# Turning y for the output projection: from TensorE to transposing DMAs, in a fused transformer block

**Profiler page.** How to read it: one execution, slowest core, us unless ns; L and a number is a source line. 1 busy time by engine, 2 the same in 40 slices (tenths; PEclk the granted TensorE clock), 3 DMA queues, 4 the chain that set the end, 5 groups by cost and what they waited for, 6 DMA issues and landing times.

```text
span 626.0 us, 22050 instructions
## 1 busy us (share of the span) xinstructions
PE 581.0 (93%) x7696; PEld 430.4 (69%) x7696; DVE 564.9 (90%) x1821; ACT 537.0 (86%) x1043; POOL 467.9 (75%) x532
## 2 busy tenths in 40 slices
PE   0558999999999999999999999999999999999874
PEld 0125677777777777777777777777777777777653
DVE  7787999899999999899999999899999999889932
ACT  2318999889998899889998899889998899889971
POOL 9004688877888788877887788877887788877983
PEclk9869999999999999999999999999999999999988
DMA  9432344434443344424443244424443344433200
GB/s 270 107 83 53 76 97 105 102 71 104 101 103 84 77 115 104 103 65 108 103 104 89 67 118 103 102 63 111 103 103 83 74 121 103 100 80 96 54 1 18
DMA packets 67598, 58.32 MB, mean 93 GB/s; under 512 B 8608, under 2 KB 67104, under 8 KB 67488
## 3 DMA queue, kind: packets, MB, share of 16 engines
q1 hardware_dynamic: 67488, 56.91, 38.0%
HBM read 4.32 MB, written 2.10 MB: 10 GB/s over the span
## 4 chain that ended last, share of the span: by engine, by line
PE 87%; DVE 7%; issue 2%; ACT 2%; POOL 2%; DMA 0%; POOLq 0%; DVEq 0%; ACTq 0%
PE job L750 29%; PE score L750 23%; PE y L750 17%; PE approx L750 11%; PE job L785 4%; DVE approx L657 1%; PE approx L825 1%; DVE stats L582 1%; POOL p_lo L421 1%; DVE xn L610 1%; DVE qk L627 1%; PE job L801 1%; ACT p L505 1%; DVE w_lo L604 0%; PE job L765 0%
## 5 line engine op out<-in xcount | busy, mean ns | idle before, releaser
L421 POOL TENSOR_TENSOR p_lo<-p,p_hi 128x512 f16<-128x512 f32 x256 | 298.8, 1174 | 125.2 <-ACT p_hi L512 123.6
L657 DVE CUSTOM_DVE_ANT_0 approx<-approx,maskb 128x512 f32<-128x512 f32 (+3 forms) x512 | 241.5, 506 | 14.2 <-PE approx L750 13.9
L505 ACT ACTIVATE p<-score 128x512 f32<-128x512 f32 x320 | 197.4, 617 | 35.5 <-PE score L750 34.1
L512 ACT ACTIVATE p_hi<-p 128x512 f16<-128x512 f32 x320 | 209.2, 654 | 2.0
L750 PE MATMUL score<-stack 128*128 128x128 f16 (+6 forms) x1408 | 209.8, 264 | 0.6 <-ACT p L505 0.6
L750 PE MATMUL y<-v_hi,p_hi 128*128 128x65 f16 x1280 | 149.0, 194 | 4.1 <-POOL p_lo L421 2.2
L750 PE MATMUL y<-v_lo,p_hi 128*128 128x64 f16 x1280 | 149.4, 193 | 0.0
L750 PE MATMUL y<-v_hi,p_lo 128*128 128x65 f16 x1280 | 149.3, 193 | 0.0
L750 PEld LDWEIGHTS y<-v_hi,p_hi 128*128 128x128 f16 x1280 | 120.9, 98 | 21.8 <-issue 5.2
L750 PE MATMUL approx<-stack 128*128 128x512 f16 (+3 forms) x512 | 122.9, 302 | 8.1 <-DMA stack<-qk 3.5
L750 PEld LDWEIGHTS y<-v_lo,p_hi 128*128 128x128 f16 x1280 | 118.5, 98 | 8.6
(11 more groups left out here) (84 smaller groups left out, 959.0 us busy)
## 6 DMA issues: line engine op xcount, KB each, us to landing
stack<-qk SPq DMA_DIRECT2D x384, 128.0 KB, 2.4
xs<-x_dram SPq DMA_DIRECT2D x8, 256.0 KB, 5.6
out_dram<-res SPq DMA_DIRECT2D x8, 256.0 KB, 2.6
stack<-mrow SPq DMA_DIRECT2D x64, 2.0 KB
w_raw<-wqT_dram SPq DMA_DIRECT2D x1, 512.0 KB, 4.7
w_raw<-wkT_dram SPq DMA_DIRECT2D x1, 512.0 KB, 5.9
w_raw<-wvT_dram SPq DMA_DIRECT2D x1, 512.0 KB, 6.9
w_raw<-wo_dram SPq DMA_DIRECT2D x1, 512.0 KB, 8.2
```

Source lines behind the costliest of these rows:

```text
L421: pool.tensor_tensor(p_lo[:, p % 2, s], p32[:, p % 2, s], p_hi[:, p % 2, s], ALU.subtract).then_inc(p_lo_pool, 1)
L505: nc.scalar.activation(p32[:, p % 2, c * 512:(c + 1) * 512], score_bank[(CH * p + c) % 2][:, :], ACT.Exp, scale=SCALE).then_inc(exp_done, 1)
L512: nc.scalar.activation(p_hi[:, p % 2, c * 512:(c + 1) * 512], p32[:, p % 2, c * 512:(c + 1) * 512], ACT.Copy).then_inc(p_hi_done, 1)
L657: last = V.tensor_tensor_reduce(src[:, at:at + w], src[:, at:at + w], maskb[:, T - w:T], 1.0, LOWEST, ALU.add, ALU.max, mx[:, b, h * TT + ...
```

**Old kernel.**

| engine | busy us | share of the span | instructions |
|---|---|---|---|
| PE (matmul) | 581.0 | 93% | 7696 |
| DVE (VectorE) | 564.9 | 90% | 1821 |
| ACT (ScalarE) | 537.0 | 86% | 1043 |
| POOL (GpSimd) | 467.9 | 75% | 532 |

**Computes.**

```python
xn = _layernorm(x, axis=-1)                        # x: 8 x 512 x 128, float32
# attention: 16 heads of 64, causal
q = jnp.einsum('ntc,hdc->nhtd', x, w_q)
k = jnp.einsum('ntc,hdc->nhtd', x, w_k)
v = jnp.einsum('ntc,hdc->nhtd', x, w_v)
a = softmax(where(causal, -inf, q @ k.T * scale))
y = jnp.einsum('nhts,nhsd->nthd', a, v).reshape(n, t, -1)
attn = y @ w_o
# ffn
s = jnp.einsum('btd,dm->btm', x, Win) + bin_
h = jax.nn.relu(s[..., None] * W1 + b1)
g = jnp.einsum('btmh,mh->btm', h, W2) + b2
ffn = jnp.einsum('btm,md->btd', g, Wout) + bout
return x + attn + ffn                              # both on xn
```

**Change tried.** The Y jobs leave the loop (one is left, in the epilogue, for the very last pair). In a slot ScalarE now rounds y32 in SBUF to y_hi at place 1, VectorE makes y_lo at place 2, and SyncE issues two transposing DMAs (y_hi and y_lo, 128x512 float16, 128 KB each) that write yT. y_hi and y_lo are double-buffered. The O jobs wait for the DMAs' semaphores instead of the reading of the Y job, and SyncE waits until the O job of the batch before has read the part of yT that is to be overwritten.

```diff
@@ jobs_of
-        if place == 3 and not (first and slot == 0):
-            found.append(("Y", slot - 1))
@@
+    def yT_free(n, p):
+        if p < 6:
+            return o_job(n - 1, n == 1, p // 3) + 1
+        return o_job(n, False, -1) + 1
@@
+        y_hi = sb("y_hi", [P, 2, TT, P], f16)
+        y_lo = sb("y_lo", [P, 2, TT, P], f16)
@@ sync
+            def turn_y(n, p):
+                g = PAIRS * n + p
+                if positive(n):
+                    sp.wait_ge(job_done, yT_free(n, p))
+                    sp.sem_inc(sp_on, 1)
+                for a, (part, ready) in enumerate(((y_hi, y_hi_done), (y_lo, y_lo_done))):
+                    sp.wait_ge(ready, g + 1)
+                    sp.sem_inc(sp_on, 1)
+                    sp.dma_start_transpose(yT[:, p, a, :].rearrange("p (i t) -> p i t", t=P),
+                                           part[:, p % 2].rearrange("p i d -> p (i d)")).then_inc(y_turned[p % 2], 16)
@@ sync, body, in the loop over the places, behind the job's own DMAs
+                        if c == 2 and not (first and slot == 0):
+                            turn_y(n if slot else n - 1, (slot - 1) % PAIRS)
@@ scalar
+            def y_high(g, p):
+                act.wait_ge(y32_done, 2 * g + 2)
+                if positive(g - 1):
+                    act.wait_ge(y_turned[p % 2], 32 * (g // 2))
+                nc.scalar.activation(y_hi[:, p % 2], y32[:, p % 2], ACT.Copy).then_inc(y_hi_done, 1)
@@ scalar, body
+                        if c == 1 and not (first and slot == 0):
+                            y_high(g - 2, p)
@@ vector
+            def y_low(g, p):
+                b = p % 2
+                dve.wait_ge(y_hi_done, g + 1)
+                V.tensor_tensor(y_lo[:, b], y32[:, b], y_hi[:, b], ALU.subtract).then_inc(y_lo_done, 1)
@@ vector, body
+                        if c == 2 and not (first and slot == 0):
+                            y_low(PAIRS * n + slot - 1, slot - 1)
@@ tensor, job, kind "O"
                     pairs = O_PAIRS[which]
-                    pe.wait_ge(job_read, y_read)
+                    g = PAIRS * (n - 1 if which < 0 else n) + pairs[-1]
+                    last_pair = g == PAIRS * NB - 1
+                    for p in range(g - 1, g + 1):
+                        if p == g and last_pair:
+                            pe.wait_ge(job_read, y_read)
+                        else:
+                            pe.wait_ge(y_turned[p % 2], 32 * (p // 2 + 1))
```

More of the change, by code:

```diff
@@ L148, in o_before, with o_job @@
         return base - len(done) + done.index(("O", 1))
+    def o_job(n, first, which):
+        return job_base(n, first) + listing(first, False).index(("O", which))
+    def yT_free(n, p):
+        if p < 6:
+            return o_job(n - 1, n == 1, p // 3) + 1
+        return o_job(n, False, -1) + 1
     def v_jobs_done(n, first, pair):
@@ L265, in transformer_block @@
         y32_done = sem("y32_done")
+        y_hi_done = sem("y_hi_done")
+        y_lo_done = sem("y_lo_done")
+        y_turned = [sem(f"y_turned{b}") for b in range(2)]
         ffn_step = sem("ffn_step")
@@ L908, in body @@
                                 x_read=at["X", 0] + 1 if j[:2] == ("Q", PAIRS) else None,
-                                y_read=at["Y", O_PAIRS[j[1]][-1] - PAIRS * (j[1] < 0)] + 1 if j[0] == "O" else None,
                                 o_read=at["O", -1] + 1 if j[0] == "R" else None)
```

**Forecast.** TensorE was taken as the bound in the steady part. Of 28 us taken off it, VectorE's 22 us idle less 6 us for its subtraction left about 16, counted as 13: 627.85 - 13, about 615 us, range 604 to 638.

**Effect.** Change in run time: +4.3%.

The changed kernel takes 656.42 us (median of 4 runs, 651.59 to 657.22) beside 628.13 us of the kernel before on the same chip: a ratio of 1.043, with a 95% interval of 1.041 to 1.046. It is slower by 28 us.

The account below looks back on a forecast made before the run.

Parts of the forecast that it names:

- TensorE bounds the kernel; of 28 us of relief, VectorE lets about 16 through: Steady part: TensorE loses 28 us of transposes, nearly all on the path; VectorE is full after about 16, 13 counted.
- The subtraction takes 775 ns in place of 683, 6 us in all: VectorE's subtraction, reading SBUF instead of PSUM, was to grow by 0.09 us a pair, 6 us in all.
- The transposing DMAs are off the path if they land like copies: SyncE's two transposing DMAs of a pair were to cost nothing if as quick as same-size copies, landing in 2.4 us.
- The slack that I named: For the transposing DMAs: the turned y isn't needed until a slot later, a slot being about 8.9 us.
- The strongest way to the other side: Transposes of 5 us fill the queue, next pair's stack loads wait about 1.5 us: about 640 us; chance of slower 0.25.
- ScalarE's rounding grows by 3 us, which it can bear: ScalarE's rounding was to grow by about 0.05 us a pair (602 to 654 ns), 3 us, within its slack.

**Why the prediction was wrong.**

The main cause of the slower time is one VectorE instruction. The subtraction that makes the low half now reads both operands from SBUF and takes a mean of 1082 ns in place of 683; that one operand, moved in the kernel before with nothing else changed, cost 24 of the 28 us. The transposing DMAs are the second cost, and VectorE had no room for either in most of a batch.

**TensorE bounds the kernel; of 28 us of relief, VectorE lets about 16 through.** This step failed. I took VectorE's idle share of 4.4% over a 70 us stretch as slack that every slot has. Cut into the eight slots of a batch, the trace before shows VectorE idle for 0.07 to 0.23 us of 8.4 to 10 in slots 0 to 5, and for 1.1 us in slots 6 and 7. In most of a batch TensorE and VectorE were both full, and a TensorE that is 100% busy didn't show that it alone set the pace: a matmul of 512 columns is recorded for 0.38 us while the next one starts after 0.22, so short waits don't show as idle. With three of the four transposes of a pair left out of the kernel before, which takes 21 us off TensorE (0.33 us a pair), the time fell by 7.3 us, from 628.4 to 621.1.

**The subtraction takes 775 ns in place of 683, 6 us in all.** This term was mis-sized, and it is the main cause of the outcome. It takes 1082 ns on average, 25 us more in all, on an engine without slack. In the kernel before, with the one operand moved from PSUM to SBUF and nothing else, the time rose from 628.4 to 652.6 us: 24 us, nearly the whole loss of 28. There the instruction took 1185 ns, so the change's own 1082 is worth somewhat less; with the DMAs out of the way, a PSUM operand in the changed kernel gave 17.7 us back (651.6 to 633.9). The 775 ns that I took as its price were the mean of another instruction, `p_lo` on VectorE. In the kernel before, 38 of the 64 `p_lo` took 0.68 to 0.69 us, and the 26 that began while GpSimd had more than 0.13 us of an instruction to go took up to 1.56. A mean of two modes was read as a constant. Here is the subtraction of y by the GpSimd instruction that it overlaps longest (from the traces; count, mean us, least and most):

| kernel | beside GpSimd's p_lo | beside fg | beside ft or nothing |
|---|---|---|---|
| before: PSUM and SBUF operand | 57, 0.68 (0.68 to 0.69) | 5, 0.69 | 2, 0.68 |
| changed: two SBUF operands | 42, 1.16 (0.68 to 1.49) | 19, 0.95 (0.68 to 1.22) | 2, 0.68 |
| changed, subtraction from PSUM | 45, 0.68 (0.67 to 0.68) | 13, 0.68 | 5, 0.68 |

With an operand in PSUM GpSimd's work doesn't touch it. With both in SBUF, what counts is which of the two began first. In the changed kernel 48 subtractions began while GpSimd had more than 0.13 us of a `p_lo` or `fg` to go, and each of them ended 0.54 to 0.56 us after that instruction did; the other 15 took 0.68 us. One of the 48, on VectorE and then on GpSimd (start, duration):

```profile
330.07 1.16 DVE L713 TENSOR_TENSOR y_lo<-y,y_hi 128x512 f16<-128x512 f32 x1
```

```profile
329.53 1.16 POOL L447 TENSOR_TENSOR p_lo<-p,p_hi 128x512 f16<-128x512 f32 x1 [1.09 <-ACT p_hi L538]
330.67 0.91 POOL L459 TENSOR_SCALAR ft<-fr,w2s 128x256 f32<-128x256 f32 x1
```

The `p_lo` ends at 330.69; the subtraction ends at 331.23, 0.54 us later, so it did most of its 0.68 us of work behind the other. The `ft` that GpSimd began at 330.67, while the subtraction was under way, took 0.91 us instead of the 0.48 that it takes as a rule. Each holds the other up. The Trainium skill says in GPSIMD Engine Reference, Specifications, that GpSimd's SBUF interfaces are shared with VectorE, with contention for VectorE's instructions that are in a 2-port perf mode or have two SBUF inputs. For two SBUF inputs the table above agrees, 0.68 us against a mean of 1.16.

**The transposing DMAs are off the path if they land like copies.** They do land like copies, a median of 2.4 us beside 2.5, and yet they weren't off the path. TensorE waited 7.7 us in 7 times for the low half of yT, and 14.9 us in 12 times in the kernel whose subtraction reads PSUM. What the step left out is the queue. A transpose holds SyncE's queue for 1.2 us, a plain copy of the same size for 0.6, so the two of a pair add 2.4 us to the 4.8 us of DMA issues that a slot had. The queue's waiting for the row maxima, between 200 and 420 us of the span, fell from 84.6 to 17.3 us. In the changed kernel the low half then lay ready for a median of 2.7 us, and up to 4.1, before its DMA was issued; landing came on top, and in seven of 63 took 3.0 to 4.2 us. Whether another queue for the transposes would take this cost away wasn't tried. Without the DMAs, the changed kernel took 651.6 us in place of 656.4, and with the subtraction from PSUM 633.9 in place of 649.5. The slack that I named, that the turned y isn't needed until a slot later, was true for the first pairs of an O job but not for its last: that pair is turned at the middle of one slot and needed early in the next. The Trainium skill says in Advanced Engine Details and Errata, X-Bar Transpose (TRN2), that such DMAs are as fast as regular ones. By the landing time this case agrees. By the time of all packets it is a little more: 5.3 us of all 16 engines per MB for what was added (49.8% of 653.4 less 38.0% of 626.0 us, for 16.5 MB), against 4.2 for what the same queue moved before, nearly all of it the copies (38.0% of 626.0 us for 56.9 MB).

**The strongest way to the other side: transposes of 5 us that fill the queue, so that TensorE waits for the stack loads.** The side came true, the mechanism only in part. The queue did fill, with DMAs that held it for 1.2 us and not for 5, and what came late was the turned y and not the stack loads, for which TensorE waited no longer than before. Alone this was the smaller cost. The range of 604 to 638 us had no room for a slower VectorE, since I had priced that instruction as if certain.

**ScalarE's rounding grows by 3 us, which it can bear.** It did: 631 ns in place of 602, 2 us in all, and ScalarE is busy for 83% of the span in place of 86%.

**What is left.** With both costs taken away the new order is still 6.4 us slower than the kernel before (633.9 against 627.5), although TensorE has its 28 us less to do. A part is the place of the subtraction ahead of the reading of the X job (the one that turns the normalised x), which cost slot 3 of each batch 0.5 us and came back when it was moved. Slot 1 remains 0.55 us longer: in it VectorE's `p_lo` now begins after GpSimd's and takes 1.34 us in place of 0.76. That is read from the traces; no run was made that keeps the two apart. Slot 0 remains 0.3 us longer; the reason stays open.

**What to carry to other kernels.**

Before work is taken off the busiest engine, cut the steady part into the periods of the loop and look at the second engine in each one: an average idle share of 4% can be 1% in most periods and 12% in a few, and only the former is what the relief will meet. When an elementwise instruction moves its operand from PSUM to SBUF, price it with GpSimd busy beside it, by the distribution of a like instruction in the trace and not by its mean; here that was 0.68 us, or 0.55 us plus what GpSimd's instruction still had to go, 1.16 on average. And a DMA whose median landing fits into its slack still needs a look at how full its queue is, at its slowest cases, and at the first reader in the order of the program.

**What the runs showed of the hardware.**

- A 128x512 subtraction of VectorE with float32 and float16 inputs takes 0.68 us with one input in PSUM, whatever GpSimd does. With both in SBUF it takes 0.68 us where it begins first; where GpSimd's `p_lo` or `fg` is under way with more than 0.13 us to go, it ended 0.54 to 0.56 us after that one in 48 of 48 cases of the changed kernel. Beside GpSimd's subtraction the mean is 1.16 (1.37 in the kernel before with its operand moved, up to 1.69). The lengthening goes both ways: GpSimd's `ft` went from 543 to 690 ns in the changed kernel, and its `p_lo` from 1174 to 1260 in the kernel before with the operand moved.
- A transposing DMA of a 128x512 float16 tile within SBUF holds SyncE's queue for 1.2 us, twice the 0.6 us of a plain one of the same size, and at times 2.25 us or more, up to 2.48.
- After a long stall of TensorE the granted clock fell: in the changed kernel with its subtraction from PSUM, in the stretch of 7 us with 2.05 us of idle TensorE, it was 0.81, in the next one 0.94, then 1.00, as a mean over the stretch of the two levels of 1.2 and 2.4 GHz. Two matmuls of 512 columns right after the wait took 1.06 us together, where they take 0.59 at the full clock. So a wait of 2.05 us for a DMA cost more than itself: its slot took 12.6 us, against 8.9 in the kernel that has no such DMA.
